# Where the transposed slice weights are made: half in the gathering, half behind the mixer, with ScalarE's copies ahead of its roots

### What is the reference?

```python
# slice attention: H, P, G = 8, 64, 64, so sw has 512 weights a token
sw = softmax((xm @ W_slice.T + b_slice) / temp)          # per token and head, over 64 slices
st = einsum('bhnc,bhng->bhgc', fx, sw) / (sw.sum(2) + 1e-5)  # gathering, over all tokens
ot = _hydra(st, ...)                                     # the mixer, on 64 slices
out = einsum('bhgc,bhng->bhnc', ot, sw) @ out_w.T + out_b    # scatter, back to the tokens
x = x + out
# graph attention
xn = layernorm(x)
e = leaky_relu(xn @ a[:F] + (xn @ a[F:]).T, 0.2)          # 4096 x 4096, in factors
U = softmax(where(adj > 0, e, -9e15))
prop_u = U @ xn
```

### Which lines change?

The gathering turns each pair's first tile, ScalarE copies it, and it is stored transposed; only second tiles are stored as they are. The mixer loads and turns 16 second tiles instead of 32, in a ring of four single tiles, with one turned after its last product instead of 17. The scatter loads its groups from two tiles' rows. There ScalarE copies turned tiles and rows before it takes the root. Two small loads move from the scatter to the mixer. VectorE and ScalarE raise and exponentiate only the first half of r_rows ahead of att1, and the second half inside it. Chain semaphores of VectorE become one.

```diff
@@ slice_gather
-                    sp.dma_start(core.sw_dram[bass.ds(u, 1), :, :].rearrange("a p f -> p (a f)"), sw[:, b, :]).then_inc(sw_stored[b], 16)
+                    sp.dma_start(core.sw_dram[bass.ds(u, 1), :, :].rearrange("a p f -> p (a f)"), sw[:, b, HG:2 * HG]).then_inc(sw_stored[b], 16)
+                    sp.wait_ge(swT_ready, u + 2)
+                    sp.dma_start(core.swT_dram[bass.ds(2 * u, 1), :, :].rearrange("a p f -> p (a f)"), swT[:, b, :]).then_inc(swT_stored[b], 16)
...
+            def keep_turned(u, b):
+                act.wait_ge(gathered_pair, u + 5)
+                act.wait_ge(swT_stored[b], 8 * u + 16 - 8 * b)
+                nc.scalar.activation(swT[:, b, :], turn_ps[:, :], ACT.Copy).then_inc(swT_ready, 1)
...
                 if inside or k < pairs:
                     exponentials(k, m % 2)
+                if inside or k >= 2:
+                    keep_turned(k - 2, m % 2)
...
-                        ins = nc.tensor.matmul(gath[:, g, :], sw[:, m % 2, at:at + P], xn[:, m, q, :], start=False, stop=False)
+                        nc.tensor.matmul(gath[:, g, :], sw[:, m % 2, at:at + P], xn[:, m, q, :], start=False, stop=False)
+                pe.wait_ge(swT_ready, u + 1)
+                for g in range(4):
+                    ins = nc.tensor.transpose(turn_ps[:, g * P:(g + 1) * P], sw[:, m % 2, g * P:(g + 1) * P], core.ident[:, :])
                 ins.then_inc(gathered_pair, 1)
@@ mixer
-SW_RING = 3
+SW_RING = 4
-TURNS = (2, 2, 2, 1, 2, 2, 2, 1, 1, 17)
+TURNS = (2, 2, 2, 1, 2, 2, 2, 1, 1, 1)
...
-    slots = [core.sw[:, 0, :], core.sw[:, 1, :], sw_third[:, :]]
+    swT = st.sb("swT", [P, SW_RING, HG])
+    slots = [core.sw[:, 0, HG:2 * HG], core.sw[:, 1, HG:2 * HG], core.sw[:, 0, 0:HG], core.sw[:, 1, 0:HG]]
...
             load(2)
+            load(3)
+            sp.dma_start(core.a_cols[:, :], a["L1_gnn_a"]).then_inc(core.coef_in, 16)
+            sp.dma_start(core.coef[:, :], a["L1_gnn_temp"].partition_broadcast(P)).then_inc(core.coef_in, 16)
...
-                sp.wait_ge(swT_ready, 2 * i + 2)
-                sp.dma_start(core.swT_dram[PAIR_ORDER[i]], swT[:, i % SW_RING, :, :].rearrange("p q n -> p (q n)")).then_inc(swT_stored[i % SW_RING], 16)
+                sp.wait_ge(swT_ready, i + 1)
+                sp.dma_start(core.swT_dram[2 * PAIR_ORDER[i] + 1], swT[:, i % SW_RING, :]).then_inc(swT_stored[i % SW_RING], 16)
@@ scatter_and_factors
-                    sp.dma_start(swT[:, g % 2, c, :, :, :].rearrange("p q k n -> p (q k n)"), core.swT_dram[2 * g + c]).then_inc(swT_in[g % 2], 16)
+                    sp.dma_start(swT[:, g % 2, c, :, :, :].rearrange("p q k n -> p q (k n)"),
+                                 core.swT_dram[4 * g + 2 * c:4 * g + 2 * c + 2].rearrange("q p n -> p q n")).then_inc(swT_in[g % 2], 16)
...
             for k in range(NB + 2):
-                if k < NB:
-                    roots(k)
                 if k >= 2:
                     copy_turned(k - 2)
                 if k >= 3:
                     copy_rows(k - 3)
+                if k < NB:
+                    roots(k)
...
-            for c in range(4):
+            for c in range(2):
                 part = core.r_rows[:, c * N // 4:(c + 1) * N // 4]
                 nc.vector.tensor_scalar(part, part, top_all[:, :], 0.0, ALU.add, ALU.max).then_inc(rows_raised, 1)
@@ propagate_first
+                if n == RING:
+                    act.wait_ge(rows_raised, 1)
+                    nc.scalar.activation(second_rows, second_rows, ACT.Exp, scale=SLOPE - 1.0).then_inc(rows_exped, 1)
+                if n == NT:
+                    act.wait_ge(rows_exped, 1)
...
+            nc.vector.tensor_scalar(second_rows, second_rows, core.top_all[:, :], 0.0, ALU.add, ALU.max).then_inc(rows_raised, 1)
             for n in range(units):
```

More of the change, by code:

```diff
@@ L77, in __init__, with own @@
     def __init__(self, nc, args, out):
-        self.nc, self.args, self.out = nc, args, out
+        self.nc, self.args, self.out, self.chain = nc, args, out, None
     def stage(self, name):
         return Stage(self, name)
+    def own(self, dve):
+        self.chain = self.chain or Chain(dve, self.ctx.enter_context(self.nc.semaphore("dve_own")))
+        return self.chain
 class Stage:
@@ L298, in gcn_propagate @@
     w_in = st.sem("w_in")
-    dve_own = st.sem("dve_own")
     with st.block() as block:
@@ L347, in _ @@
         def _(dve):
-            own = Chain(dve, dve_own)
+            own = core.own(dve)
             def read_strip(s):
@@ L532, in slice_gather @@
     gath = st.ps("gath", [P, 4, F])
+    turn_ps = st.ps("turn_ps", [P, HG])
+    swT = st.sb("swT", [P, 2, HG])
     rooted = st.sem("rooted")
@@ L541, in slice_gather @@
     gathered_pair = st.sem("gathered_pair")
+    swT_ready = st.sem("swT_ready")
     sw_stored = [st.sem(f"sw_stored{k}") for k in range(2)]
+    swT_stored = [st.sem(f"swT_stored{k}") for k in range(2)]
     gath_done = st.sem("gath_done")
     x_stored = st.sem("x_stored")
-    dve_own = st.sem("dve_own")
     pairs = NT // 2
@@ L570, in _ @@
                 sp.sem_inc(sw_stored[b], 16)
+                sp.sem_inc(swT_stored[b], 16)
             sp.dma_start(natural(core.x_dram), core.x[:, :, :]).then_inc(x_stored, 16)
@@ L577, in _ @@
                     sp.wait_ge(sw_ready, u + 3)
-                    sp.dma_start(core.sw_dram[bass.ds(u, 1), :, :].rearrange("a p f -> p (a f)"), sw[:, b, :]).then_inc(sw_stored[b], 16)
+                    sp.dma_start(core.sw_dram[bass.ds(u, 1), :, :].rearrange("a p f -> p (a f)"), sw[:, b, HG:2 * HG]).then_inc(sw_stored[b], 16)
+                    sp.wait_ge(swT_ready, u + 2)
+                    sp.dma_start(core.swT_dram[bass.ds(2 * u, 1), :, :].rearrange("a p f -> p (a f)"), swT[:, b, :]).then_inc(swT_stored[b], 16)
             for b in range(2):
                 sp.wait_ge(sw_stored[b], 16 * (pairs // 2 + 1))
+                sp.wait_ge(swT_stored[b], 16 * (pairs // 2 + 1))
             sp.wait_ge(x_stored, 16)
@@ L694, in _ @@
             pe.sem_inc(exped, 2)
+            pe.sem_inc(swT_ready, 1)
             banks = gath[:, :, :].rearrange("p g f -> p (g f)")
@@ L810, in mixer @@
     otT = st.sb("otT", [P, 4, G])
-    sw_third = st.sb("sw_third", [P, 2 * HG])
-    swT = st.sb("swT", [P, SW_RING, 2, HG])
-    slots = [core.sw[:, 0, :], core.sw[:, 1, :], sw_third[:, :]]
+    swT = st.sb("swT", [P, SW_RING, HG])
+    slots = [core.sw[:, 0, HG:2 * HG], core.sw[:, 1, HG:2 * HG], core.sw[:, 0, 0:HG], core.sw[:, 1, 0:HG]]
     ps = [st.ps(f"ps{k}", [P, BANK]) for k in range(6)]
@@ L836, in load @@
                 if i >= SW_RING:
-                    sp.wait_ge(turned, 2 * (i - SW_RING) + 2)
+                    sp.wait_ge(turned, i - SW_RING + 1)
                 sp.dma_start(slots[i % SW_RING], core.sw_dram[PAIR_ORDER[i]]).then_inc(sw_in[i % SW_RING], 16)
             load(2)
+            load(3)
+            sp.dma_start(core.a_cols[:, :], a["L1_gnn_a"]).then_inc(core.coef_in, 16)
+            sp.dma_start(core.coef[:, :], a["L1_gnn_temp"].partition_broadcast(P)).then_inc(core.coef_in, 16)
             for i in range(PAIRS):
@@ L958, in keep_turned @@
                 for n in range(done, done + tiles):
-                    i = n // 2
-                    if n % 2 == 0 and i >= SW_RING:
-                        act.wait_ge(swT_stored[i % SW_RING], 16 * (i // SW_RING))
+                    if n >= SW_RING:
+                        act.wait_ge(swT_stored[n % SW_RING], 16 * (n // SW_RING))
                     act.wait_ge(turned, n + 1)
-                    nc.scalar.activation(swT[:, i % SW_RING, n % 2, :], turn_ps[:, n % 2, :], ACT.Copy).then_inc(swT_ready, 1)
+                    nc.scalar.activation(swT[:, n % SW_RING, :], turn_ps[:, n % 2, :], ACT.Copy).then_inc(swT_ready, 1)
                 done += tiles
@@ L995, in turn @@
                 for n in range(done, done + tiles):
-                    i = n // 2
-                    if n % 2 == 0 and i >= 2:
-                        pe.wait_ge(sw_in[i % SW_RING], 16 * (i // SW_RING + (1 if i % SW_RING == 2 else 0)))
                     if n >= 2:
+                        pe.wait_ge(sw_in[n % SW_RING], 16 * (n // SW_RING + (n % SW_RING >= 2)))
                         pe.wait_ge(swT_ready, n - 1)
                     for k in range(4):
-                        at = n % 2 * HG + k * P
-                        last = tr(turn_ps[:, n % 2, k * P:(k + 1) * P], slots[i % SW_RING][:, at:at + P], core.ident[:, :])
+                        last = tr(turn_ps[:, n % 2, k * P:(k + 1) * P], slots[n % SW_RING][:, k * P:(k + 1) * P], core.ident[:, :])
                     last.then_inc(turned, 1)
@@ L1082, in slice_attention @@
         core.sw = st.sb("sw", [P, 2, 2 * HG])
+        core.coef_in = core.late.sem("coef_in")
         core.x_back = [core.late.sem(f"x_back{k}") for k in range(4)]
@@ L1101, in scatter_and_factors @@
     rstd = st.sb("rstd", [P, NT])
-    a_cols = st.sb("a_cols", [F, 2])
+    a_cols = core.a_cols
```

(27 more changed lines are left out.)

### What did one profiled run look like?

The page is one execution under the profiler, slowest core; times in us unless marked ns, Lnnn a source line. Parts: engine busy times, 40 slices in busy tenths (PEclk is TensorE's granted clock), DMA queues, the critical chain, the costliest instruction groups (busy, mean ns, idle before and its releaser), DMA issues. The chain is left out here.

```text
span 1257.8 us, 12611 instructions
## 1 busy us (share of the span) xinstructions
PE 1041.3 (83%) x4089; PEld 518.6 (41%) x4089; DVE 766.0 (61%) x1199; ACT 591.1 (47%) x1057; POOL 40.9 (3%) x55
## 2 busy tenths in 40 slices
PE   1887899995787656759999999944999999849997
PEld 1333334443456546634444344421333333315564
DVE  4333444435896413249888898866888888763332
ACT  3444332204884320145555555524777777515564
POOL 0000000000100200000000000000000020020000
PEclk9999999997999868859999999976999999958999
DMA  8999999972524973200000000002030497035785
GB/s 295 419 421 419 419 417 421 407 258 76 180 117 168 337 279 137 75 9 1 1 1 1 1 1 1 1 0 76 8 145 8 173 160 127 3 133 210 285 314 197
DMA packets 68943, 210.60 MB, mean 167 GB/s; under 512 B 6901, under 2 KB 21141, under 8 KB 60438
## 3 DMA queue, kind: packets, MB, share of 16 engines
q1 hardware_dynamic: 62598, 194.14, 40.6%
q0 software_dynamic: 6288, 15.73, 5.7%
HBM read 144.84 MB, written 23.07 MB: 134 GB/s over the span
## 5 line engine op out<-in xcount | busy, mean ns | idle before, releaser
L422 PE MATMUL gcn_acc<-gcnp_cols,gcnp_y 128*128 128x512 f32 x512 | 230.2, 607 | 42.8 <-DMA gcnp_cols<-in_adjT 41.7
L1627 PE MATMUL att_acc<-att2p_z,keep_x 128*128 128x512 f32 x512 | 223.2, 598 | 28.7 <-DVE att2p_z L1605 28.6
L1422 PE MATMUL att_psum<-att1p_z,keep_x 128*128 128x512 f32 x512 | 230.7, 603 | 16.1 <-DVE att1p_z L1387 16.1
L1376 ACT ACTIVATE att1p_z<-attn_r_rows,attn_token 128x2048 f32<-128x2048 f32 x64 | 133.9, 2095 | 123.0 <-PE att_psum L1422 120.9
L1587 ACT ACTIVATE att2p_above<-attn_r_rows,attn_token 128x1024 f32<-128x1024 f32 x128 | 158.6, 1241 | 69.8 <-DVE att2p_z L1605 64.9
L1605 DVE SCALAR_TENSOR_TENSOR att2p_z<-att2p_above,attn_token,masked_mask 128x1024 f32<-128x1024 f32 x128 | 164.6, 1287 | 38.0 <-PE att_acc L1627 37.9
L422 PEld LDWEIGHTS gcn_acc<-gcnp_cols,gcnp_y 128*128 128x128 f32 x512 | 97.4, 194 | 175.0 <-issue 170.6
L1387 DVE SCALAR_TENSOR_TENSOR att1p_z<-att1p_z,attn_token,masked_mask 128x2048 f32<-128x2048 f32 x64 | 150.3, 2348 | 18.1 <-ACT att1p_z L1376 18.0
L1627 PEld LDWEIGHTS att_acc<-att2p_z,keep_x 128*128 128x128 f32 x512 | 88.3, 191 | 163.1 <-DVE att2p_z L1605 99.6
L1422 PEld LDWEIGHTS att_psum<-att1p_z,keep_x 128*128 128x128 f32 x512 | 95.3, 191 | 138.6 <-issue 120.6
L340 ACT ACTIVATE gcnp_rows<-gcnp_rows 128x1344 f32<-128x1344 f32 (+7 forms) x56 | 75.8, 1353 | 145.2 <-DMA gcnp_rows<-in_adj 145.1
(11 more groups left out here) (304 smaller groups left out, 949.4 us busy)
## 6 DMA issues: line engine op xcount, KB each, us to landing
gcnp_cols<-in_adjT SPq DMA_DIRECT2D x64, 1024.0 KB, 10.6
mlp_picked<-masked_mask SPq DMA_DIRECT2D x64, 512.0 KB, 3.8
sw_scratch<-slice_sw SPq DMA_DIRECT2D x16, 512.0 KB, 2.6
swT_scratch<-mix_swT SPq DMA_DIRECT2D x16, 512.0 KB, 6.1
scat_swT<-swT_scratch SPq DMA_DIRECT2D x16, 512.0 KB, 4.5
masked_mask<-in_L_ffn_WrT SPq DMA_DIRECT2D x2, 4096.0 KB, 12.1
masked_mask<-masked_mask POOLq DMA_DIRECT2D x2, 4096.0 KB, 38.2
gcnp_rows<-in_adj SPq DMA_DIRECT2D x12, 672.0 KB, 8.6
```

Source lines behind the costliest of these rows:

```text
L422: last = nc.tensor.matmul(acc[:, c, :], y[:, t % 2, :], cols[:, 2 * (t % 2) + k // 4, (c % 4) * BANK:(c % 4 + 1) * BANK], start=t == 0, st ...
L1376: nc.scalar.activation(z[:, n % RING, :], core.r_rows[:, half * HALF:(half + 1) * HALF], ACT.Relu, scale=core.token[:, j, LOW:LOW + 1], bi ...
L1422: last = nc.tensor.matmul(core.psum[:, ACC_BANKS[half][k], :], core.x[:, j, :], z[:, n % RING, k * BANK:(k + 1) * BANK], start=j == 0, sto ...
L1627: last = nc.tensor.matmul(acc[:, 2 * c + k, :], core.x[:, j, :], z[:, c % 2, k * BANK:(k + 1) * BANK], start=j == 0, stop=j == NT - 1)
```

### How long did it take before?

| what | before |
|---|---|
| time, median of 3 | 1259.96 us |
| profiled execution: time, span | 1259.58 us, 1257.8 us |
| gathering, 318 to 393 us: TensorE, VectorE, ScalarE busy, of 75 us | 59.6, 67.5, 56.5 |
| mixer, 393 to 425: TensorE busy, granted clock, DMA share | 26.1 of 32 us, 1.00, 0.76 |
| behind the mixer, 425 to 458: the same | 15.4 of 33 us, 0.68, 0.92 |
| scatter, 458 to 534: the same | 53.8 of 76 us, 0.83, 0.36 |
| one tile turned: four transposes on TensorE; copy on ScalarE | 0.42 to 0.66 us; 0.60 us |
| sw stored, a pair: issue to landing | 2.6 us |
| scatter, one group: products for the attention factors, TensorE | 1.0 + 1.1 us to 1.7 + 2.1 us |
| ends of blocks: last scaled slices; first VectorE work of the scatter; first att1 unit | 393.4; 455.0; 558.0 us |

### What was expected?

VectorE was taken to bound the gathering, stores and turns the mixer's end, TensorE's waits the scatter. Gathering +3, mixer's end -23.5, its chain +0.5, scatter -14, factors -1.3 gave -35.3, from 1260 to 1224 us, range 1213 to 1235.

### What happened to the run time?

The edit saved 2.7% of the run time.

| | before | after |
|---|---|---|
| median | 1260.37 us (4 runs, 1259.01 to 1262.96) | 1226.14 us (4 runs, 1225.31 to 1227.70) |
| ratio | | 0.9728, 95% interval 0.9709 to 0.9746 |
| profiled execution: time, span | 1259.58, 1257.8 us | 1225.31, 1223.5 us |

The kernel is 34.2 us faster, 2 us from the predicted 1224. The table cuts the spans of the two traces at the same events; the differences add up to the whole 34.3 us between the spans.

What follows compares the result with a forecast made beforehand.

Steps and rivals of the forecast that it cites:

- The gathering stays bound by VectorE: Gathering: a pair stays at VectorE's 4.70 us, added turns and copy nearly filling idle time; 0 to 0.1 us a pair.
- the tail: End of the gathering block: one more turn, copy and a store (2.6 us to land) add 2 us.
- a ring of ScalarE and TensorE: Gathering: this ring replaces VectorE as bound, over 2.5 us a pair (40 us), about 1265 us; chance of slower 0.02.
- The turns behind the mixer are gone: Mixer's end: one turn instead of 17 after the way back, so the block ends near 431.5 us: -23.5 us.
- its chain: Mixer's own chain of work: the first loads behind turn 2 may cost it 0.5 us.
- copy, store and the landing under the reload of x take about 4 us: Mixer's end: what the one turn left after the way back still costs, about 4 us.
- The scatter: Scatter block: copies ahead of the root remove six TensorE waits of 2.9 us (17.5), some 3 us return: -14 us.
- the wait that comes back: Scatter: TensorE's next turn needs VectorE's normalised tiles, so some 3 us of the saved waits return.
- the clock as a possible gain: Scatter: a busier TensorE could be granted more clock; nothing was counted for it.
- the cover: Scatter: products cover 2.1 to 3.7 us of the 3.2 us from VectorE's add starting to normalised tiles.
- The row factors: Factors: VectorE raises two parts of four (2.74 us together), -1.3 us; the second half hides behind the propagation's first ScalarE unit.

### Why was the prediction right, and which of its terms were not?

The time fell to 1226.1 us where 1224 was forecast, inside the range of 1213 to 1235. There are two main causes of about equal size: turns that no longer stand behind the mixer, where 27.2 us without VectorE work became 7.3, and ScalarE's copies ahead of its roots in the scatter, where TensorE now waits less and is granted more clock. With ScalarE's order put back in the changed kernel it took 1243.5 us, so the moved turns and the small parts are worth 18.6 us against the 1262.1 us of the kernel before on the same chip. With ScalarE's order alone the kernel before took 1245.3 us, 16.8 less. Each of the two is known to some 4 or 5 us; their sum, 35.4 us, agrees with the 34.2 of the whole change. The forecast's own sum is rounded twice in small (17.5 less 3 is 14.5, not 14, and 1260 less 35.3 is 1224.7), which changes nothing.

**The gathering stays bound by VectorE: right.** From the first to the last normalised tile it took 70.5 us before (307.4 to 377.9) and 70.4 after (308.4 to 378.8), with four more turns and a copy in each pair. TensorE's wait for VectorE fell from 0.77 to 0.33 us a pair; ScalarE's copy fills the time in which it waited for turned tiles. The forecast was +3 us, 2 of them for the tail (one more turn, copy and store); the block grew by 2.4, all in the tail. The rival, a ring of ScalarE and TensorE that sets the pair's time, did not come. The last store was issued at 394.88 us and the next block began at 397.45. The Trainium skill ("DMA: Bandwidth & Descriptors", section "Anatomy of one DMA — SWDGE (gpsimd) path") says of transfers issued by GpSimd that they report completion only once their last byte is confirmed in the target memory, with HBM the slowest to confirm. The store here was issued by SyncE; its 2.6 us from issue to the next block fit such a wait, but no run here takes them apart.

**The turns behind the mixer are gone: right in kind, 5 us too much in size.** The forecast took 23.5 us from the idle time behind the mixer and put 0.5 on its chain. The idle time fell by 19.9 us, from 27.2 to 7.3, and the chain grew by 2.1. The step that was mis-sized is the last turn's "copy, store and the landing under the reload of x take about 4 us". The forecast knew of the reload of x, 2 MB that are loaded beside the last stores, but put too little on it: with the reload cut to an eighth the idle time was 3.1 us instead of 7.3, so 4.2 us of it come from the reload. The chain's 2.1 us are mostly clock. The mean granted clock over the mixer was 1.00 before and 0.90 after; the products by w_fx at its start took 1.92 instead of 1.16 us, behind 3.2 us in which TensorE stood idle at the block's entry where it was 1.7 before. Two variants with the mixer of before, the one with ScalarE's order alone and the one with the filled wait, had 0.95 there and took 34.7 and 34.5 us for the chain, and the changed kernel with the old order in the scatter took 35.2, also at 0.95. So at the same clock the changed mixer costs about 0.5 us more, as forecast, and one turn in it waited 1.3 us for its loaded tile; the rest of the 2.1 goes with the clock. Why the kernel before got 1.00 in its profiled execution and these did not is open.

**The scatter: the sum was too small because the clock was left out, and the wait that comes back was too small as well.** The forecast was 17.5 us of saved waits less 3 that return; it named the clock as a possible gain and counted nothing for it. The waits for ScalarE's copy did fall, from 19.0 to 1.4 us; but the wait for normalised tiles rose from 4.2 to 12.9, so 8.7 us came back instead of 3. The step that failed is the cover: behind the scatter's products TensorE has 2.1 us of factor products at the full clock, against the 3.2 us from VectorE's add to its last normalised tile, and 1.56 us of waiting remain in six of the eight groups. The 2.1 to 3.7 us of cover that the forecast used mixes rows at the full and at the half clock; at the clock that the new kernel gets, only the short ones count. A group at the full clock thus shrank from 9.0 to 7.55 us, about 8.7 us over six groups, not 14.

The stretch still fell by 21.7 us. The other 13 are TensorE's clock: the same 369 instructions kept it busy for 66.5 us before and 53.6 after. The clock stands at 2.4 GHz (1.00) or 1.2 GHz (0.50). Read in slices of 1 us, it fell six times in the scatter of the kernel before (mean 0.79), the last time for the whole of the last two groups' factors, and the tail from the last add to the copy of the factors took 17 us; after, it fell twice (mean 0.92), and the tail took 10 us. That the pauses did this, and not the work around them, is shown by a kernel in which the wait for ScalarE's copy was left as it was and filled with useless products: nothing that the useful work waited for came earlier, but the clock fell once (mean 0.95), the stretch took 75.9 us instead of 89.7, and the kernel 1245.5 instead of 1262.1 us. The Trainium skill ("TensorE: Matmul & The Clock Gate", section "HAM oscillation — how this bites in real kernels") describes a matmul loop that falls to the low clock in every turn because TensorE waits for a load there, and names as cures a loop order that keeps it busy for longer between waits, or more work per turn. These traces agree in kind: the kernel before paused for 2.9 to 3.0 us in each of six groups (and once for 4.2 us, at the third), here for another engine and not for a load.

How much of the clock is won is not fixed. The stretch took 68.0 us in the changed kernel, 73.5 in the changed kernel with the reload cut, and 75.2 in the kernel before with the order alone, at 0.92, 0.83 and 0.84 and with two, three and four falls, though the full-clock group was 7.55 us in each. Four or so of the 5.5 and 7.2 us between them lie in the tail, which ran at the low level in the two slower ones. Each was profiled once, so it is not shown how much of this belongs to the kernel and how much to the execution. That executions of one kernel differ so is seen with the reload cut: one took 1218.7 us at a mean clock of 0.944 over the whole kernel, one 1226.4 at 0.935. The profile after is the best of the three; the 13 us are its number, and with the order alone it was 7 of 14.5 us.

**The row factors: right.** From the copy of the factors to the first att1 unit the changed kernel took 7.4 us instead of 8.7, and the second half costs nothing seen inside att1: that block took 269.4 and 269.6 us in two variants that do the second half there, and 268.9, 269.2 and 270.2 in three kernels that don't. The changed kernel's own 273.0 us hold a fall of the clock at the change of halves, in its windows (start:end, length, busy times, and as the last three numbers the clock, the DMA share and GB/s). In the kernel before and three of the four variants the clock was 1.00 at that place; the fourth had 0.88 for 14 us and is the one with 270.2. What is missing from 1.00 in the first two of these rows comes to 3.4 us of full-clock work, an estimate of what the fall cost:

```profile
656.00:669.50 13.50, 10.70 (x41) 4.68 (x40) 8.46 (x13) 6.13 (x6) 0.00 (x0) 0.82 0.00 0
669.50:683.00 13.50, 13.50 (x57) 5.29 (x56) 12.03 (x8) 6.29 (x3) 0.00 (x0) 0.93 0.01 1
683.00:696.50 13.50, 13.50 (x56) 5.42 (x58) 11.92 (x7) 6.67 (x4) 0.00 (x0) 1.00 0.00 1
```

So the total was right in part by luck, because errors cancelled: 5 us too much behind the mixer, 5.3 too much of waits in the scatter, none of the 13 us of clock, and 4 us lost again in att1, most of them to a fall of the clock.

### What carries over to other kernels?

Price a removed wait by the next wait of the same engine, at the durations that it will have at the clock that it will get, not at a mean of both levels. Where the trace shows TensorE's clock falling inside a loop of short waits, the clock can be worth more than the waits: filling them with useless products is a cheap test of that, and here gained as much as the reorder (16.6 and 16.8 us). Where a block ends with a store, moving work ahead shortens the block only by as much as that store lands earlier, so look at what else loads at that moment.

### What did the runs show of the hardware that was not expected?

Adding 18 useless f32 products (36 records in the trace) to TensorE made the kernel 16.6 us faster; 13.8 us of it were seen in the stretch that they were added to, as its mean granted clock rose from 0.79 to 0.95. Two kernels with the same scatter instructions in the same order had mean clocks of 0.92 and 0.83 there, and 5.5 us between them. The last 256 KB store took 6.4 us from issue to the next block beside a 2 MB reload, and 2.2 us beside one of 0.25 MB.
